# A feed-forward block whose first product is made by one level of Strassen's scheme

## The chip, the cores and the metric

The kernel runs on the 8 NeuronCores of one Trainium2 chip. Each core does one of 8 sequences of 4096 tokens by itself; nothing passes between the cores. The metric is the time of the slowest core in device microseconds. Each core has five engines with instruction streams of their own that wait for each other through semaphores: TensorE (PE in the profile; its weight loads are PEld), VectorE (DVE), ScalarE (ACT), GpSimd (POOL) and SyncE (SP), which here only issues DMA transfers.

## The reference

One layer: an attention part without a softmax over tokens, then a feed-forward part with ternary weights, each behind a layer norm. x is [8, 4096, 1024].

```python
# attention part, on layernorm(x), itself normed once more
h = silu(normed @ W_hidden + b_hidden); v, gate = h[..., :2048], h[..., 2048:]
qk = silu(normed @ W_qk + b_qk);  q, k = qk * gamma[0] + beta[0], qk * gamma[1] + beta[1]
attn = softmax(einsum('bid,biD->bdD', q, k) / 4096)          # 2048 x 2048, per sequence
x1 = x + layernorm(x) + ((v * attn.sum(-1)) * gate) @ W_out + b_out
# feed-forward part
scale = mean(|W|);  T(W) = clip(round(W / scale), -1, 1)     # for W1 [4096, 1024] and W2 [1024, 4096]
y = layernorm(x1)
out = x1 + gelu(y @ T(W1).T + b1) @ T(W2).T + b2
```

## The kernel before

A core goes through these stages. (1) Both norms and the q/k projection; the 4096 x 2048 result stays in the big SBUF tile `qk`. (2) The 2048 x 2048 product of q and k over all tokens, with its softmax sums. (3) The attention output, in 8 groups (0 to 7) of 512 tokens. In each group TensorE makes 16 *hidden tiles* (numbers 0 to 127 over all groups), each 2 x 8 matmuls of 512 columns (L1001): v and gate. ScalarE takes a Silu of both (L855), VectorE multiplies them (the *gated product*, L670), and when the 16 are done TensorE makes the 8 halves of the group's output rows (L1027, 16 matmuls each). VectorE adds the residual and takes the second norm's statistics (L687 to L697), GpSimd makes the factors (L496, L500), ScalarE scales (L870), GpSimd stores y and x1 to DRAM (L503, L504).

The weights of the feed-forward part are made ternary beside stage 3. VectorE quantises 64 pieces of 128 x 1024 in two instructions each, a compare (L707) and a select that writes fp8 (L719), at the hidden tiles 66 to 121, in the program's order between the gated products (the table `QUANT_AT`: 8 pieces in 7 tiles). The second matrix is needed in Strassen's form: of its four quarters two go to DRAM as they are and five sums of two quarters are made by GpSimd (L485, 5 x 128x512 for each of 16 steps `a`) and stored by SP (L368). Before, pieces of the second matrix land by turns in two buffers (`w2b` and a part of `csum`), and the first matrix is written straight to its place in SBUF, where it stays. A piece's buffer is written again only when its sums are made and stored.

(4) The feed-forward part, in 8 groups of 512 tokens. The first product is plain: 32 tiles of 128 features, 8 matmuls each (L1044), in four PSUM banks, with a Gelu by ScalarE (L903). VectorE makes the sums of h that Strassen's form of the second product wants (L777); the second product has 14 products of 16 matmuls a group (L1065); VectorE adds each to one or two output rows in SBUF (L791), which SP loaded as x1 (L419, L428) and GpSimd raised by the bias (L519). At the start of this stage GpSimd issues 8 loads of 896 KB, the second matrix with its sums (L511), and SP the bias row (L417) and the first four rows of x1.

The order on each engine is the order in which the code below is written; there is no scheduler. Each wait stands in the engine's own stream, so whatever is written behind a wait on that engine waits too. Each of SP, GpSimd and ScalarE has a DMA queue of its own.

## Time and profile before

| | us |
|---|---|
| median of 3 runs (2087.33 to 2311.61) | 2087.52 |
| the profiled execution, its own time | 2088.49 |
| its span on the slowest core | 2086.9 |
| TensorE busy | 2010.5 (96%) |
| VectorE busy | 964.8 (46%) |
| ScalarE busy | 666.9 (32%) |
| GpSimd busy | 485.2 (23%) |

The span is the time between the first and the last instruction of the slowest core; the execution's own time has 1.6 us more around it. An engine is busy while one of its instructions runs; a row's "idle ahead" is the time that it stood before it, with the instruction that ended this. Matmuls overlap, so the duration of one (379 ns) is longer than the distance between two (some 216 ns). "x5" in a row in order of time means five such instructions merged; its duration is then from the start of the first to the end of the last.

### The profile page before, as it was taken

The page shows a single profiled execution, that of the slowest core. Times are in us where ns is not written, and L with a number is a line of the kernel's source. Part 1 is how long each engine was busy: PE and PEld are TensorE (multiplying, and loading weights), DVE is VectorE, ACT ScalarE, POOL GpSimd, SP SyncE. Part 2 cuts the span into 40 slices and gives each one's busy share as a digit, 9 for nine tenths or more (in the row PEclk, how much of TensorE's full clock was granted, in tenths as well). Part 3 has the DMA queues.
Part 4 walks back from the last instruction along what each step waited for, and adds up shares of the span by engine and source line. Part 5 has one row for each costly group of instructions (what it writes and reads, how often), then busy time and mean ns, then how long its engine had stood idle before and what let it go on. Part 6 is the DMA issues. An engine that isn't in the chain of part 4 may idle for free.

```text
span 2086.9 us, 27982 instructions; the slowest of 8 cores (2075.2 to 2086.9 us)
## 1 busy us (share of the span) xinstructions
PE 2010.5 (96%) x9658; PEld 942.0 (45%) x9658; DVE 964.8 (46%) x1454; ACT 666.9 (32%) x1011; POOL 485.2 (23%) x461
## 2 busy tenths in 40 slices
PE   3999999999889999999988999999999999999999
PEld 1444444555534444444433444444444444444444
DVE  4478823457943313277979652323232313131313
ACT  1566631112434574532423324030303030303030
POOL 4677730000001101034445433000000000000000
PEclk9999999999999999999999999999999999999999
DMA  9323322242169676365756648113121313130301
GB/s 177 108 81 116 108 62 41 41 61 61 31 196 285 213 234 196 94 203 180 210 187 205 172 117 243 43 38 69 33 71 31 71 31 71 31 76 26 81 21 41
DMA packets 99128, 227.37 MB, mean 109 GB/s; under 512 B 41264, under 2 KB 49584, under 8 KB 96688
## 3 DMA queue, kind: packets, MB, share of 16 engines
q1 hardware_dynamic: 57408, 171.99, 27.4%
q0 software_dynamic: 15232, 45.10, 8.9%
q10 hardware_dynamic: 26352, 8.50, 2.8%
q8 instruction: 81, 1.33, 0.3%
q14 instruction: 55, 0.45, 0.1%
HBM read 172.08 MB, written 57.67 MB: 110 GB/s over the span
## 4 chain that ended last, share of the span: by engine, by line
PE 85%; DVE 6%; DMA 5%; issue 3%; ACT 0%; DVEq 0%; POOL 0%; SPq 0%; ACTq 0%; POOLq 0%
PE psum L1044 21%; PE psum L1065 19%; PE psum L1001 14%; PE psum L1027 10%; PE psum L935 10%; PE psum L949 10%; DMA qk<-wout 2%; DMA wa<-wqk 1%; DVE nrow L707 1%; DMA qk<-w 1%; DMA gb<-w 1%; DVE qk L649 1%; DVE qk L652 1%; DVE sm L655 1%; PE psum L924 1%
## 5 line engine op out<-in xcount | busy, mean ns | idle before, releaser
L1001 PE MATMUL psum<-nt,qk 128*128 128x512 bf16 x2048 | 446.1, 380 | 7.4 <-ACT brep L855 4.8
L1044 PE MATMUL psum<-nt,qk 128*128 128x512 bf16 x2048 | 443.5, 379 | 0.7 <-ACT wa L903 0.7
L903 ACT ACTIVATE wa<-psum,pp 128x512 bf16<-128x512 f32 x256 | 175.5, 687 | 599.8 <-PE psum L1044 599.8
L1001 PEld LDWEIGHTS psum<-nt,qk 128*128 128x128 bf16 x2048 | 200.7, 98 | 250.5 <-issue 11.3
L1044 PEld LDWEIGHTS psum<-nt,qk 128*128 128x128 fp8e4 x2048 | 200.3, 98 | 242.6 <-issue 1.2
L777 DVE TENSOR_TENSOR qk<-wa 128x512 bf16<-128x512 bf16 x256 | 90.9, 427 | 356.5 <-ACT wa L903 356.5
L935 PE MATMUL psum<-wa,nt 128*128 128x512 bf16 x1024 | 232.8, 386 | 20.9 <-DMA wa<-wqk 14.3
L1027 PE MATMUL psum<-wa,qk 128*128 128x512 bf16 x1024 | 229.7, 386 | 17.2 <-DVE qk L670 15.9
L949 PE MATMUL psum<-qk 128*128 128x512 bf16 (+3 forms) x1280 | 241.4, 351 | 0.9 <-ACT qk L818 0.9
L855 ACT ACTIVATE brep<-psum,pp 128x512 bf16<-128x512 f32 x248 | 169.6, 686 | 196.7 <-PE psum L1001 193.8
L1065 PE MATMUL psum<-qk 128*128 128x512 fp8e4 x1024 | 223.6, 379 | 0.0
L519 POOL TENSOR_TENSOR xs<-xs,brep 128x1024 f32<-128x1024 f32 x24 | 56.9, 2382 | 649.8 <-DMA xs<-x_h 649.8
L791 DVE TENSOR_TENSOR xs<-xs,psum 128x512 f32<-128x512 f32 x144 | 94.6, 685 | 199.9 <-PE psum L1065 199.9
L949 PEld LDWEIGHTS psum<-qk 128*128 128x128 bf16 x1280 | 125.7, 99 | 112.8 <-issue 4.9
L469 POOL TENSOR_TENSOR csum<-csum,qk 128x512 f32<-128x512 f32 x124 | 152.7, 1232 | 62.2 <-ACT qk L818 57.5
L1027 PEld LDWEIGHTS psum<-wa,qk 128*128 128x128 bf16 x1024 | 101.6, 99 | 144.0 <-issue 27.9
L935 PEld LDWEIGHTS psum<-wa,nt 128*128 128x128 bf16 x1024 | 99.8, 99 | 139.7 <-issue 30.0
L1065 PEld LDWEIGHTS psum<-qk 128*128 128x128 bf16 x1024 | 100.2, 98 | 120.8
L670 DVE TENSOR_TENSOR qk<-brep 128x512 bf16<-128x512 bf16 x124 | 69.3, 559 | 160.7 <-ACT brep L855 160.7
L496 POOL TENSOR_TENSOR rs<-pin,half 128x1 f32<-128x1 f32 x32 | 39.4, 1230 | 393.9 <-DVE pin L697 393.9
L1065 PE MATMUL psum<-qk,wa 128*128 128x512 fp8e4 x512 | 113.1, 379 | 0.0
L818 ACT ACTIVATE qk<-psum 128x512 bf16<-128x512 f32 x128 | 76.4, 597 | 97.7 <-PE psum L935 97.5
(96 smaller groups left out, 1463.6 us busy)
## 6 DMA issues: line engine op xcount, KB each, us to landing
qk<-w SPq DMA_DIRECT2D x107, 512.0 KB, 5.5
xs<-x SPq DMA_DIRECT2D x64, 512.0 KB, 4.2
x_h<-xs POOLq DMA_DIRECT2D x32, 512.0 KB, 5.2
xs<-x_h SPq DMA_DIRECT2D x24, 512.0 KB, 5.0
out<-xs SPq DMA_DIRECT2D x24, 512.0 KB, 3.3
gb<-w SPq DMA_DIRECT2D x21, 512.0 KB, 5.2
nt_h<-nt SPq DMA_DIRECT2D x8, 1024.0 KB, 4.3
qk<-whid POOLq DMA_DIRECT2D x16, 512.0 KB, 8.1
```

The costliest lines, as they stand in the source:

```text
L469: g.tensor_tensor(out=dst, in0=dst, in1=src, op=ALU.add).then_inc(s_cs, 1)
L777: v.tensor_tensor(out=dst.rearrange("p (j m) -> p j m", m=128), in0=hblock(c0, pair, 4 * q, 4 * q + 4), in1=hblock(c1, pair, 4 * q, 4 * q ...
L791: v.tensor_tensor(out=x1, in0=x1, in1=bank(4 + (7 * pair + m) % 4), op=ALU.add if sign > 0 else ALU.subtract).then_inc(s_o, 1)
L818: a.activation(out=blocks(4 * n, 4 * n + 4, t), in_=bank(k % PRJ_BANKS).rearrange("p (j m) -> p j m", m=128), func=AF.Silu).then_inc(s_qk, 1)
L855: a.activation(out=vg(k, h), in_=bank((2 * k + h) % 4), func=AF.Silu, bias=bhid_pp[:, 16 * h + j:16 * h + j + 1]).then_inc(s_vg, 1)
L903: a.activation(out=h_sb[j], in_=bank(k % 4), func=AF.Gelu, bias=fb1_pp[:, j:j + 1]).then_inc(s_h, 1)
L935: mm = p.matmul(bank(k % PRJ_BANKS), nt4[:, (t // 4) % 2, c, (t % 4) * 128:(t % 4 + 1) * 128], wqk_sb[c][:, n * 512:(n + 1) * 512], start= ...
L949: mm = p.matmul(bank(k % 4, (b1 - b0) * 128), qk4[:, i, t, :], blocks(b0, b1, t), start=(t == 0), stop=(t == NT - 1))
L1001: mm = p.matmul(bank((2 * k + h) % 4), whid_sb[c][:, (16 * h + j) * 128:(16 * h + j + 1) * 128], nt4[:, g % 2, c, :], start=(c == 0), stop ...
L1027: mm = p.matmul(bank(4 + m % 4), a_sb[j][:, (t % 4) * 128:(t % 4 + 1) * 128], wout_sb[j][:, n * 512:(n + 1) * 512], start=(j == 0), stop=( ...
L1044: mm = p.matmul(bank(k % 4), w1q_sb[c][:, j * 128:(j + 1) * 128], nt4[:, g % 2, c, :], start=(c == 0), stop=(c == 7))
L1065: mm = p.matmul(bank(4 + n % 4), left, w2c[:, j, w, :], start=(j == 0), stop=(j == 15))
```

## The change

The first product takes Strassen's form too: for 1024 tokens at a time (4 groups G) and 256 features in two halves (64 *blocks* B, 16 a group), seven products of 4 matmuls each in place of eight. A product is a quarter of the weights, or a sum of two, times a quarter of y, or a sum of two. Four PSUM banks serve a block, by turns the lower and the upper four. The first four products of a block start the four banks; the last three are added into banks 0, 1 and 2, after ScalarE has copied the first content of these to SBUF (`take`). GpSimd combines the three copies, VectorE adds the banks to them, ScalarE takes four Gelus, two from PSUM and two from SBUF.

The first matrix no longer stays in SBUF. Its pieces go through one buffer (`w1blk`), GpSimd makes five sums a step, ScalarE copies the two quarters that are used as they are, and SP stores a quarter of the matrix at a time, four transfers of 448 KB. In the feed-forward part SP loads the 448 KB of a block into one of two buffers. The second matrix has one buffer (`w2blk`) in place of two. The pieces come in the order: two of the first matrix, two of the second. The sums of y are made by GpSimd, for the first group between the last four tiles of stage 3, for the others beside the second product. The sums of h are made by VectorE in part during the first product, in part beside the second.

```diff
+FIRST = [(0, 3, ("block", 0), True), (1, 0, ("sum", 0), True), (2, 2, ("sum", 1), True),
+         (3, 6, ("sum", 2), True), (0, 1, ("sum", 3), False), (1, 4, ("block", 3), False),
+         (2, 5, ("sum", 4), False)]
...
@@ SP @@
+                def store_w1(q):
+                    sp.wait_ge(s_w1c, 20 * (q + 1))
+                    sp.wait_ge(s_w1k, 8 * (q + 1))
+                    for j in range(4):
+                        sp.dma_start(out=w1_h[4 * q + j],
+                                     in_=w1st[:, j].rearrange("p s c m -> p (s c m)")
+                                     ).then_inc(s_w1st, 16)
...
-                            if i % 4 == 2 and i >= 6:
+                            if i % 4 == 0 and i >= 4:
                                 store_w2(i // 4 - 1)
+                            if i % 16 == 1 and i >= 17:
+                                store_w1(i // 16 - 1)
...
+                def load_w1(n):
+                    if n >= 2:
+                        sp.wait_ge(s_f1, 7 * (n - 1))
+                    if n < 64:
+                        sp.dma_start(out=w1ring[n % 2].rearrange("p s c m -> p (s c m)"),
+                                     in_=w1_h[n % 16]).then_inc(s_w1l[n % 2], 16)
...
@@ GpSimd @@
+                def sums_of_w1(a):
+                    g.wait_ge(s_q2, 4 * a + 2)
+                    if a % 4 == 0 and a:
+                        g.wait_ge(s_w1st, 16 * a)
+                    ...
+                    for n, (c0, c1, sign) in enumerate(W1SUMS):
+                        g.tensor_tensor(out=w1st[:, :, n + 2, a % 4, :], in0=blk[c0], in1=blk[c1],
+                                        op=ALU.add if sign > 0 else ALU.subtract, saturate=False
+                                        ).then_inc(s_w1c, 1)
...
+                    if t >= 28:
+                        sums_of_y(0, 5 * (t - 28), 5 * (t - 27))
...
+                        g.wait_ge(s_ev, 3 * n + 2)
+                        g.tensor_tensor(out=s3, in0=s3, in1=s2, op=ALU.subtract).then_inc(s_et, 1)
+                        g.wait_ge(s_ev, 3 * n + 3)
+                        g.wait_ge(s_et, 2 * n + 1)
+                        g.tensor_tensor(out=s1, in0=s1, in1=s3, op=ALU.add).then_inc(s_et, 1)
@@ VectorE @@
-                        if a >= 2:
-                            v.wait_ge(s_w2c, 5 * (a - 1))
-                            v.wait_ge(s_w2st[a % 2], 48 * (a // 2))
+                    dst = (w1blk, w2blk)[m][:, h * 1024:(h + 1) * 1024]
+                    if pr and h == 0:
+                        if m == 0:
+                            v.wait_ge(s_w1c, 5 * pr)
+                            v.wait_ge(s_w1k, 2 * pr)
+                        else:
+                            v.wait_ge(s_w2c, 5 * pr)
+                            v.wait_ge(s_w2st[(pr - 1) % 2], 48 * ((pr - 1) // 2 + 1))
...
+                        v.wait_ge(s_f1, 7 * B + 5)
+                        v.wait_ge(s_et, 2 * B + 2)
+                        v.tensor_tensor(out=c11, in0=c11, in1=bank(base), op=ALU.add
+                                        ).then_inc(s_d, 1)
+                        v.wait_ge(s_f1, 7 * B + 6)
+                        v.wait_ge(s_d, 4 * B + 1)
+                        v.tensor_tensor(out=c11, in0=c11, in1=bank(base + 1), op=ALU.subtract
+                                        ).then_inc(s_d, 1)
...
@@ ScalarE @@
+                            if a1 % 4 == 0 and a1:
+                                a.wait_ge(s_w1st, 16 * a1)
+                            for s, c in ((0, 0), (1, 3)):
+                                a.copy(w1st[:, :, s, a1 % 4, :], ...).then_inc(s_w1k, 1)
...
+                        take(B, 0, 0)
+                        take(B, 1, 1)
+                        if b:
+                            gelu(B - 1, 2)
+                            gelu(B - 1, 3)
+                        take(B, 2, 2)
+                        gelu(B, 0)
+                        gelu(B, 1)
@@ TensorE @@
+                        p.wait_ge(s_w1l[B % 2], 16 * (B // 2 + 1))
+                        for m, (x, slot, (kind, i), first) in enumerate(FIRST):
+                            if first:
+                                ...
+                            else:
+                                p.wait_ge(s_ev, 3 * B + x + 1)
+                            ...
+                            for c in range(4):
+                                mm = p.matmul(bank(4 * (B % 2) + x), w1ring[B % 2][:, slot, c, :],
+                                              right[:, c * 512:(c + 1) * 512],
+                                              start=(first and c == 0), stop=(c == 3), ...)
```

On GpSimd, group 5 of stage 3 (`rs`, `ra`: the norm's factors; `csum<-w2b` and `csum<-csum`: sums of the second matrix) stood before:

```order
L485 TENSOR_TENSOR csum<-w2b 128x512 x5
L485 TENSOR_TENSOR csum<-csum 128x512 x5
L485 TENSOR_TENSOR csum<-w2b 128x512 x5
L485 TENSOR_TENSOR csum<-csum 128x512 x5
L485 TENSOR_TENSOR csum<-w2b 128x512 x5
L496 TENSOR_TENSOR rs<-pin,half 128x1
L500 TENSOR_TENSOR ra<-pin,rs 128x1
L503 DMA y_h<-gb 128x1024
L504 DMA x_h<-xs 128x1024
```

and in that group it has now (`qk<-w2b`: sums of the first matrix, from its one buffer):

```order
L550 TENSOR_TENSOR qk<-w2b 128x4x128 x5
L560 TENSOR_TENSOR csum<-csum 128x512 x5
L550 TENSOR_TENSOR qk<-w2b 128x4x128 x5
L560 TENSOR_TENSOR csum<-csum 128x512 x5
L550 TENSOR_TENSOR qk<-w2b 128x4x128 x5
L560 TENSOR_TENSOR csum<-csum 128x512 x5
L550 TENSOR_TENSOR qk<-w2b 128x4x128 x5
L560 TENSOR_TENSOR csum<-csum 128x512 x5
L550 TENSOR_TENSOR qk<-w2b 128x4x128 x5
L593 TENSOR_TENSOR rs<-pin,half 128x1
L597 TENSOR_TENSOR ra<-pin,rs 128x1
```

Each step's sums of the second matrix now have those of the first ahead of them, and the norm's factors stand behind them all.

On SP, from the end of stage 3 on, before:

```order
L382 DMA xs<-x 128x1024
L368 DMA w_h<-csum 128x512 x2
L368 DMA w_h<-csum 128x2560
L375 DMA_TRANSPOSE nt<-y_h 128x8x128 x4
L417 DMA brep<-fb 128x1024
L419 DMA xs<-x_h 128x1024 x3
L419 DMA brep<-x_h 128x1024
L424 DMA out<-xs 128x1024 x2
```

and now (`csum<-w_h`: a block's weights; `w_h<-qk`: a quarter of the first matrix):

```order
L412 DMA w_h<-qk 128x3584 x4
L405 DMA w_h<-csum 128x512 x2
L405 DMA w_h<-csum 128x2560
L428 DMA xs<-x 128x1024
L466 DMA csum<-w_h 128x3584 x2
L477 DMA brep<-fb 128x1024
L479 DMA xs<-x_h 128x1024 x3
L479 DMA brep<-x_h 128x1024
L466 DMA csum<-w_h 128x3584 x16
L487 DMA out<-xs 128x1024 x2
```

The weights of two blocks are asked for ahead of the bias row and the rows of x1, those of all others behind them.

On ScalarE, one block of a group, as it stands now (`gb<-psum`, `nrow<-psum`: copies; the others are Gelus; before there were only Gelus of PSUM):

```order
L1056 COPY gb<-psum 128x512 x2
L1069 ACTIVATE qk<-gb,pp 128x512
L1069 ACTIVATE wa<-gb,pp 128x512
L1056 COPY nrow<-psum 128x512
L1069 ACTIVATE qk<-psum,pp 128x512
L1069 ACTIVATE wa<-psum,pp 128x512
```

The third copy of a block stands behind the two Gelus from SBUF that end the block before.

## Rows read from the trace of the kernel before

**Rows 1.** The page, part 4: the chain of waits by engine.
```profile
PE 85%; DVE 6%; DMA 5%; issue 3%; ACT 0%; DVEq 0%; POOL 0%; SPq 0%; ACTq 0%; POOLq 0%
```

**Rows 2.** TensorE, 880 to 1253 us: waits; in order of time (start, duration, wait ahead).
```profile
PE psum L1027 <- DVE qk L670: 15.9, 5, 7.2
...
985.64 55.42 PE L1001 MATMUL psum<-nt,qk 128*128 128x512 bf16 x256
1051.45 26.79 PE L1027 MATMUL psum<-wa,qk 128*128 128x512 bf16 x113 [7.16 <-DVE qk L670]
1225.57 27.79 PE L1027 MATMUL psum<-wa,qk 128*128 128x512 bf16 x128
```

**Rows 3.** Groups by line: busy us, mean ns, idle ahead; the first feed-forward product.
```profile
L1044 PE MATMUL psum<-nt,qk 128*128 128x512 bf16 x2048 | 443.5, 379 | 0.7 <-ACT wa L903 0.7
```

**Rows 4.** GpSimd in order of time: five sums for each of three fours.
```profile
961.81 5.30 POOL L485 TENSOR_TENSOR csum<-csum 128x512 fp8e4<-128x512 fp8e4 x5 [6.34 <-DVE csum L719]
1000.20 7.09 POOL L485 TENSOR_TENSOR csum<-w2b 128x512 fp8e4<-128x512 fp8e4 x5 [3.61 <-DVE w2b L719]
1014.49 8.27 POOL L485 TENSOR_TENSOR csum<-csum 128x512 fp8e4<-128x512 fp8e4 x5 [7.19 <-DVE csum L719]
```

**Rows 5.** VectorE in order of time, with and without GpSimd's sums beside it.
```profile
997.38 0.42 DVE L670 TENSOR_TENSOR qk<-brep 128x512 bf16<-128x512 bf16 x1
997.71 0.75 DVE L707 TENSOR_SCALAR nrow<-qk,wmean 128x1024 bf16<-128x1024 f32 x1
998.70 1.28 DVE L719 SCALAR_TENSOR_TENSOR w2b<-qk,wmean,nrow 128x1024 fp8e4<-128x1024 f32 x1 [0.24 <-DVE nrow L707]
1005.03 1.31 DVE L670 TENSOR_TENSOR qk<-brep 128x512 bf16<-128x512 bf16 x1
1014.65 1.59 DVE L707 TENSOR_SCALAR nrow<-qk,wmean 128x1024 bf16<-128x1024 f32 x1
1016.35 1.93 DVE L719 SCALAR_TENSOR_TENSOR qk<-qk,wmean,nrow 128x1024 fp8e4<-128x1024 f32 x1
```

**Rows 6.** SP's stores of the sums, their landing (L368); other transfers: KB, landing us.
```profile
1012.25 0.85 SPq L368 DMA_DIRECT2D w_h<-w2b  x2
1013.15 0.42 SPq L368 DMA_DIRECT2D w_h<-csum  x1
...
DMA to landing us min/median/max: 3.2/5.1/8.7
...
nt_h<-nt SPq DMA_DIRECT2D x8, 1024.0 KB, 4.3
...
nt<-nt_h SPq DMA_DIRECT2D x2, 1024.0 KB, 8.0
```

**Rows 7.** GpSimd, then SP, at the start of the feed-forward stage.
```profile
1256.53 0.56 POOL L496 TENSOR_TENSOR rs<-pin,half 128x1 f32<-128x1 f32 x1 [2.00 <-DVE pin L697]
1260.49 5.70 POOL L511 DMA_DIRECT2D qk<-w_h  x8
1295.81 2.35 POOL L519 TENSOR_TENSOR brep<-brep 128x1024 f32<-128x1024 f32 x1 [2.06 <-DMA brep<-x_h]
...
1264.52 0.34 SPq L417 DMA_DIRECT2D brep<-fb  x1
```

**Rows 8.** ScalarE, VectorE, GpSimd: forms that a block of the change uses; a Silu.
```profile
1260.12 2.42 ACT L903 ACTIVATE wa<-psum,pp 128x512 bf16<-128x512 f32 x4
...
L842 ACT COPY wa<-psum 128x512 f32<-128x512 f32 x13 | 7.6, 585 | 83.4 <-PE psum L949 83.4
...
1351.15 1.29 DVE L791 TENSOR_TENSOR xs<-xs,psum 128x512 f32<-128x512 f32 x2 [2.17 <-PE psum L1065]
...
204.67 1.16 POOL L469 TENSOR_TENSOR csum<-csum,qk 128x512 f32<-128x512 f32 x1 [0.97 <-ACT qk L818]
...
943.62 0.69 ACT L855 ACTIVATE brep<-psum,pp 128x512 bf16<-128x512 f32 x1 [1.04 <-PE psum L1001]
```

**Rows 9.** Landing of x1's rows (L428, 512 KB each).
```profile
DMA to landing us min/median/max: 3.9/5.3/6.7
```

318 lines of the change are left out of this document (215 added, 103 removed).

## Prediction

> **What bounds the kernel now.** I read the chain of waits first: 85% of it is TensorE's own work [rows 1], so a change pays only if it shortens TensorE's work and puts no wait in its place. Then TensorE's order of time, for where it already waits. In the quantising stage (groups 4 to 7 of the attention output) it runs the 256 hidden matmuls of a group in 55.4 us without a gap and then waits for VectorE's gated product, 15.9 us in five waits, the longest 7.2 [rows 2]: VectorE is late there already. The feed-forward stage has one wait of 0.7 us and else matmuls at 443.5 / 2048 = 216.6 ns [rows 3]. Last I read what VectorE, GpSimd and the queues do in the stages that the change loads: [rows 4 to 9].
>
> **The change, part by part.** *Matmuls.* The first product falls from 2048 to 64 blocks x 28 = 1792 matmuls of 512 columns: 256 x 216.6 ns = **-55.4 us**, if TensorE stays the bound of each block (28 x 0.2166 = 6.06 us).
>
> *The ring of a block.* It may not stay so. TensorE's seventh product waits for ScalarE's third copy. That copy stands behind the last two Gelus of the block before, and those behind the first two, which wait for VectorE, which waits for GpSimd's addition, which waits for the third copy of that block. One turn of this ring: GpSimd's addition 1.16; VectorE's first two additions, the second waiting for the first, 2 x 0.69 + 0.1; ScalarE's Gelu, copy, copy, Gelu, Gelu, copy. Four Gelus back to back took 2.42, so (2.42 - 0.69) / 3 = 0.58 apart; a copy is 0.10 shorter, so 0.48, the last one in full 0.585: 3 x 0.58 + 2 x 0.48 + 0.585 = 3.29 [rows 8]. Three hand-overs at 0.2 each, as from VectorE's end at 999.98 to GpSimd at 1000.20 [rows 4, 5]. Sum 1.16 + 1.48 + 3.29 + 0.6 = 6.5 us, above 6.06. 64 x 0.45 = 29 us, less about 2 us of slack at the start of each of four groups (the first copies come well ahead of their products): +20. So the first product gives **-35 us**. Bounds: -55 if the hand-overs are hidden; +10 if GpSimd's addition stretches as its sums do next to VectorE (7.09 to 8.27 against 5.30 for five [rows 4]), which makes the turn some 7.1 us. I take the middle since VectorE's additions read PSUM, and next to such work (after 961.81) five sums took only 5.30.
>
> *Quantising.* Call four pieces (A0, A1 of the first matrix, B0, B1 of the second) a four. Now GpSimd makes ten sums for a four, not five, and one buffer for each matrix takes the place of two for the second: B0 waits until the sums of the B before are made and their stores have landed. Fours end now every 1014.49 - 1000.20 = 14.3 us, against 3.5 x 55.4 / 16 = 12.1 us in which TensorE uses up the same 3.5 hidden tiles [rows 2, 4]; that is why VectorE is late. GpSimd and VectorE slow each other: five sums take 5.30 us alone and 7.09 to 8.27 next to quantising; VectorE's compare takes 0.75 alone and 1.59 next to sums, its select 1.28 and 1.93, its gated product 0.42 and 1.31 [rows 4, 5]. The new turn, from B1 of one four to the next: five sums next to VectorE 7.7; meanwhile A0 and A1 at 2 x 3.6 with two gated products fit in some 9; two short stores issued in 0.9 and the long one 5.1 to its landing [rows 6], 6.0; then B0's select 1.28, B1's 0.75 + 0.24 + 1.28, two gated products, in all 4.3 (the A sums fall into the wait for the stores); hand-overs 0.3. 7.7 + 6.0 + 4.3 + 0.3 = 18.3 us, 4.0 more than now. In group 4 three turns, and 4.8 for the first four (its B pieces now run next to the A sums): +17. In group 5 GpSimd's and ScalarE's first step also waits for the store of a quarter of the first matrix, four transfers of 448 KB: 1024 KB took 4.3 us in the best stretch and 8.0 in this one [rows 6], so 7.5 to 14, taken as 11. The first B sums start some 23.4 us after the first gated product (A0, A1 4.8; store 11; A sums 7.4) in place of about 10: +13.4, and three turns 12: +26. In group 6 three turns and the third quarter's store near its end, 12 + 11 or so: +24. In group 7 six tiles without pieces follow and VectorE catches up: 0. Together **+67 us**, all of it TensorE's wait for the gated product, since VectorE already ends last there. Bounds: 15 (no slow-down, stores at 3.2, which leaves the turn near 14 and only the quarter stores) and 105 (stores at 8.7, sums at 8.27).
>
> The Trainium skill (SBUF — State Buffer, section Who interferes with whom) says that a VectorE instruction with two SBUF inputs, or in a two-port mode, and a GpSimd instruction that reads SBUF shut each other out whole, the second waiting for the first. The rows show both stretched, neither stopped for the other's whole length; by the rule the times of the two would add, which is the third rival below.
>
> *The start of the feed-forward stage.* Let H be the end of the last hidden product, 1225.6 [rows 2]. Before, GpSimd's last tile begins at H+30.9 and its eight loads of the second matrix at H+34.9, 4.0 later [rows 7]. Now five sums of y (5.3, as the sums alone [rows 4]) stand ahead of each of the last four tiles. GpSimd needs 5.3 + 4.0 = 9.3 a tile where TensorE delivers one in 32 x 0.2166 = 6.9. First tile at about H+10, done H+14; three more: H+41.9. ScalarE's first copy stands behind the last tile's normalisation, so TensorE, which starts at H+27.8 and reaches the fifth product at H+31.3, stands until about H+41. Worse follows. From H+41.9 the 7.3 MB of the second matrix load; SP's bias row and four rows of x1, 2.6 MB, wait for the last tile's store; and only behind these in SP's order stands the load of the third block's weights. Before, the same 10 MB were in at 1295.8, when GpSimd's addition could start on the row issued last, 35.3 us after their start [rows 7]. So the rows are in at H+77 and the block's 448 KB, at 10 MB / 35.3 us, at H+79. TensorE would have wanted it at 27.8 + 2 x 6.06 = H+39.9. **+39 us**. Bounds: 10 (the copy's wait alone, if the weights overtake the rows) and 50 (GpSimd's sums stretched to 7.7).
>
> *At nothing.* ScalarE's two copies of a four (0.6 each) lie in the 1.04 us that it idles ahead of every Silu [rows 8]; the transposed loads moved into groups 4 and 5 stand in SP's queue ahead of work that is not due. The sums of later groups' y, 20 x 1.16 to 1.65 = 23 to 33 us on GpSimd, lie beside 97 us of second product, behind row additions that end about 64 us into it: without that cover at most 10 us, three times. VectorE there has 12 additions and 5 sums of 2048 columns a pair of tiles, about 15 us of 24. Each block's weights are asked for when the block two earlier ends, 6.06 us ahead; 512 KB landed in 3.9, 5.3 and 6.7 us at least, at the median and at most [rows 9], mostly two transfers at a time, so 448 KB alone need 3.5 to 4.6.
>
> **Sum.** The profiled execution took 2088.5 us (span 2086.9), 1.0 above the median of the runs. 2088.5 - 35 + 67 + 39 = 2159.5, say **2160 us**.
>
> **Rivals.**
> 1. *VectorE keeps its turn* (faster). Place: B0's wait for the stores. It decides at a turn of 14.3 us: if the stores land while A0 and A1 are still being quantised, no gated product is later than now. For it: stores landed in 3.2 us at best [rows 6]. Against: ten sums for five next to a VectorE that is late with five. With the start at its lower bound and the ring hidden: 2088.5 - 55 + 10 = 2043.
> 2. *Half of it* (same). The turn grows to 15 or 16 us only (+20), the first product gives -45 and the start +35: 2098. For it: the two engines stretch less while VectorE stands.
> 3. *The two engines add up* (slower still). VectorE alone per four 4 x (0.75 + 1.28) + 3.5 x 0.42 = 9.6, ten sums alone 10.6: 20.2 a turn, 1.9 above 18.3, nine turns: 2160 + 17 = 2177, and the ring at its slow bound beside it, +25: 2202. Against: the rows show overlap.
> 4. *The weights of a block come late.* At the longest landing, 6.7, with issue and hand-over 7.2 us a block, 0.7 over the ring, 64 times: 2205. Against: the queue is otherwise empty then.
>
> **Chances.** Forecast, 2130 to 2195: 0.54. Rival 1: 0.09. Rival 2: 0.18. Rival 3: 0.13. Rival 4: 0.06. A measurement of this kernel tells 2% (42 us) from no change. So faster 0.09, within 2% 0.18, slower 0.73. The range that leaves out rival 1, part of rival 2 and the far ends: 2095 to 2210.
>
> **What would show it.** Right: TensorE's waits for the gated product at the starts of output groups 4, 5, 6 grow from 16 us to some 80; GpSimd's fp8 sums double in number and one four follows the next by 18 us; in the first feed-forward group TensorE stands for a DMA ahead of its third block, some 30 us; later blocks follow each other by 6.5 us with a short stop ahead of the seventh product, for ScalarE. Wrong: blocks at 6.06 us (the ring is hidden), fours at 14 us (rival 1), 20 us (rival 3), stops ahead of each block's first product for a DMA (rival 4), or a third block that starts right behind the second.

## The result, and the profile after

The changed kernel takes 2191.64 us, median of four runs (2188.92 to 2195.39), against 2087.43 for the kernel before on the same chip: ratio 1.0503, 95% interval 1.0479 to 1.0526. It is slower by 104 us; 2160 was forecast, with a range from 2095 to 2210. Its profiled execution has a span of 2192.2 us on core 1, the core that was also the slowest before.

The page of the changed kernel, part 1 (busy time of the engines) and part 4 (the chain of waits by engine), to be held against [rows 1]:

```profile
PE 1992.1 (91%) x9402; PEld 915.0 (42%) x9402; DVE 1197.2 (55%) x1530; ACT 763.6 (35%) x1235; POOL 860.6 (39%) x749
...
PE 67%; DVE 8%; DMA 7%; POOL 6%; ACT 6%; issue 5%; SPq 1%; DVEq 0%; ACTq 0%; POOLq 0%
```

TensorE's share of the chain fell from 85% to 67%: the time went into waits for all the others, not for one of them. Where, the busy times by stretch tell. Each row is one output group (4, 5, 6, 7) from TensorE's first hidden product to the next group's; columns: the stretch and its length, then busy us (and instructions) of TensorE, its weight loads, VectorE, ScalarE, GpSimd, then TensorE's mean granted clock. The changed kernel:

```profile
core 1: us, PE busy (x) PEld busy (x) DVE busy (x) ACT busy (x) POOL busy (x), PEclk, DMA share, GB/s
895.33:995.26 99.93, 86.31 (x388) 38.35 (x387) 81.28 (x85) 30.11 (x44) 68.15 (x57) 0.95 0.62 171
995.26:1120.36 125.10, 93.68 (x385) 39.70 (x384) 83.68 (x84) 29.58 (x45) 67.04 (x58) 0.85 0.67 169
1120.36:1246.21 125.85, 91.78 (x385) 39.08 (x384) 90.83 (x86) 30.48 (x45) 77.44 (x65) 0.86 0.53 173
1246.21:1338.67 92.46, 85.40 (x386) 38.01 (x385) 69.85 (x69) 27.95 (x41) 63.46 (x56) 0.96 0.42 141
sum 443.34, PE 357.17 PEld 155.14 DVE 325.65 ACT 118.12 POOL 276.08; mean PE 89.29 PEld 38.78 DVE 81.41 ACT 29.53 POOL 69.02
```

and the kernel before, same four groups:

```profile
898.33:985.64 87.31, 85.03 (x388) 38.22 (x387) 66.19 (x85) 26.83 (x36) 38.37 (x36) 0.98 0.58 184
985.64:1078.08 92.44, 85.28 (x386) 38.08 (x385) 74.85 (x86) 26.75 (x36) 41.50 (x36) 0.96 0.66 201
1078.08:1170.31 92.23, 85.66 (x385) 38.05 (x384) 75.70 (x84) 26.75 (x36) 46.56 (x41) 0.96 0.59 185
...
sum 354.87, PE 338.85 PEld 151.95 DVE 269.56 ACT 107.08 POOL 157.23; mean PE 84.71 PEld 37.99 DVE 67.39 ACT 26.77 POOL 39.31
```

These four groups lost 443.3 - 354.9 = 88.5 us. Three things are to be seen. GpSimd's work grew by 118.9 us, which is what the change adds. VectorE's grew by 56.1 us with about the same number of instructions (324 against 325): they took longer. TensorE's grew by 18.3 us, also with the same instructions: in groups 5 and 6 its mean granted clock was 0.85 and 0.86, where it had been 0.96. TensorE's waits in the four groups (views of waits: what waited, for what, us, times, longest):

```profile
PE psum L1183 <- ACT brep L990: 53.0, 12, 11.6
PE psum L1209 <- DVE qk L783: 33.2, 5, 17.0
```

86.2 us, against 15.9 [rows 2]: +70.3, and with the 18.3 of slower matmuls 88.6, all of the loss. Only 33.2 of it is the wait for the gated product that was forecast; the larger part is for ScalarE's Silu in the middle of the hidden products.

The feed-forward stage takes 849.6 us on core 1 from its first product to its last, 19.8 more than before (829.8). TensorE in order of time at its start, and three rows from its middle:

```profile
1339.53 2.75 PE L1240 MATMUL psum<-nt,csum 128*128 128x512 bf16 x12
1355.80 1.86 PE L1240 MATMUL psum<-nt,csum 128*128 128x512 bf16 x4 [13.52 <-ACT gb L1056]
...
1381.88 1.86 PE L1240 MATMUL psum<-nt,csum 128*128 128x512 bf16 x4 [17.15 <-ACT w2b L1056]
...
1395.14 1.86 PE L1240 MATMUL psum<-qk,csum 128*128 128x512 bf16 x4 [8.86 <-DMA csum<-w_h]
...
1432.57 1.03 PE L1240 MATMUL psum<-qk,csum 128*128 128x512 bf16 x4
1433.89 1.89 PE L1240 MATMUL psum<-qk,csum 128*128 128x512 bf16 x8 [0.30 <-ACT gb L1056]
...
1439.07 1.03 PE L1240 MATMUL psum<-qk,csum 128*128 128x512 bf16 x4
```

The start has three stops, 39.5 us in all, and right behind each of them four matmuls take 1.86 us in place of 1.03 (granted clock from 1381.9 to 1383.7 us: 0.50, the lower of its two levels, 1.2 GHz). Then a block follows the one before by 1439.07 - 1432.57 = 6.50 us, with a stop of 0.30 ahead of the seventh product, for ScalarE's third copy. Behind the first group the other three take 103.2 us each; 16 blocks of 28 matmuls at 216.6 ns [rows 3] would be 97.0.

In some sessions on the chip one or both dies ran slower for a while, the kernel before too, so five of the runs below have no ratio, and the stages of every run are read on the cores whose group 1 took the usual 82.9 us (all eight of the changed kernel, at least two of every other).

### The profile page after: what moved, and what is told of

It reads as the page before. It is cut to its first block, busy times and chain, and to the rows that moved or that the text cites. A ratio compares the mean times of both kernels' runs of the same rounds, so it can differ in the third digit from the quotient of the medians.

```text
span 2192.2 us, 29366 instructions; the slowest of 8 cores (2170.4 to 2192.2 us)
## 1 busy us (share of the span) xinstructions
PE 1992.1 (91%) x9402; PEld 915.0 (42%) x9402; DVE 1197.2 (55%) x1530; ACT 763.6 (35%) x1235; POOL 860.6 (39%) x749
## 3 DMA queue, kind: packets, MB, share of 16 engines
q1 hardware_dynamic: 73024, 208.69, 30.3%
## 4 chain that ended last, share of the span: by engine, by line
PE 67%; DVE 8%; DMA 7%; POOL 6%; ACT 6%; issue 5%; SPq 1%; DVEq 0%; ACTq 0%; POOLq 0%
PE psum L1268 17%; PE psum L1183 11%; PE psum L1240 11%; PE psum L1131 10%; PE psum L1117 9%; PE psum L1209 8%; POOL csum L560 3%; ACT qk L1069 2%; ACT wa L1069 2%; DVE nrow L819 1%; DMA w_h<-qk 1%; DMA csum<-w_h 1%; DMA xs<-x 1%; DMA qk<-w 1%; POOL gb L627 1%
## 5 line engine op out<-in xcount | busy, mean ns | idle before, releaser
L1183 PE MATMUL psum<-nt,qk 128*128 128x512 bf16 x2048 | 463.8, 389 | 60.4 <-ACT brep L990 57.7
L1268 PE MATMUL psum<-qk 128*128 128x512 fp8e4 x1536 | 334.1, 379 | 0.0
L1240 PE MATMUL psum<-nt,csum 128*128 128x512 bf16 x1024 | 236.4, 382 | 30.9 <-ACT w2b L1056 17.4
L1209 PE MATMUL psum<-wa,qk 128*128 128x512 bf16 x1024 | 230.1, 387 | 33.2 <-DVE qk L783 33.2
L1268 PEld LDWEIGHTS psum<-qk 128*128 128x128 bf16 x1536 | 150.0, 98 | 181.3 <-issue 1.0
L1240 PE MATMUL psum<-qk,csum 128*128 128x512 bf16 x768 | 188.7, 384 | 23.5 <-DMA csum<-w_h 8.9
L783 DVE TENSOR_TENSOR qk<-brep 128x512 bf16<-128x512 bf16 x124 | 86.8, 701 | 172.4 <-ACT brep L990 172.3
L1056 ACT COPY gb<-psum 128x512 f32<-128x512 f32 x128 | 72.6, 592 | 295.8 <-PE psum L1240 295.8
L1131 PEld LDWEIGHTS psum<-qk 128*128 128x128 bf16 x1280 | 125.5, 99 | 112.6 <-issue 4.6
L1240 PEld LDWEIGHTS psum<-nt,csum 128*128 128x128 fp8e4 x1024 | 97.5, 98 | 158.9 <-issue 51.1
L550 POOL TENSOR_TENSOR qk<-w2b 128x512 fp8e4<-128x512 fp8e4 x80 | 110.8, 1415 | 49.2 <-DMA w_h<-qk 27.0
L1240 PEld LDWEIGHTS psum<-qk,csum 128*128 128x128 fp8e4 x768 | 72.2, 98 | 129.2 <-issue 53.1
```

The costliest lines, as they stand in the source:

```text
L550: g.tensor_tensor(out=w1st[:, :, n + 2, a % 4, :], in0=blk[c0], in1=blk[c1], op=ALU.add if sign > 0 else ALU.subtract, saturate=False).the ...
L783: v.tensor_mul(a_sb[k % 16], vg(k, 0), vg(k, 1)).then_inc(s_a, 1)
L1131: mm = p.matmul(bank(k % 4, (b1 - b0) * 128), qk4[:, i, t, :], blocks(b0, b1, t), start=(t == 0), stop=(t == NT - 1))
L1183: mm = p.matmul(bank((2 * k + h) % 4), whid_sb[c][:, (16 * h + j) * 128:(16 * h + j + 1) * 128], nt4[:, g % 2, c, :], start=(c == 0), stop ...
L1209: mm = p.matmul(bank(4 + m % 4), a_sb[j][:, (t % 4) * 128:(t % 4 + 1) * 128], wout_sb[j][:, n * 512:(n + 1) * 512], start=(j == 0), stop=( ...
L1240: mm = p.matmul(bank(4 * (B % 2) + x), w1ring[B % 2][:, slot, c, :], right[:, c * 512:(c + 1) * 512], start=(first and c == 0), stop=(c == 3),
```

## Experiments

All comparisons of stages below are medians over cores of a profiled execution. "Groups 4 to 7" is from the first hidden product of group 4 to the first feed-forward product, "feed-forward" from there to the last matmul, "first" the first of its four first-product groups and "later" the mean of the other three (for the kernel before: its eight shorter groups).

| kernel | group 4 | 5 | 6 | 7 | groups 4 to 7 | first | later | feed-forward | ratio to before |
|---|---|---|---|---|---|---|---|---|---|
| before | 86.5 | 92.4 | 92.2 | 82.9 | 353.8 | 56.1 | 55.3 | 829.8 | 1 |
| changed | 100.2 | 122.2 | 120.5 | 92.2 | 436.0 | 145.8 | 103.1 | 846.8 | 1.0503 |
| third copy first | 101.1 | 122.7 | 121.0 | 92.2 | 437.6 | 143.2 | 98.0 | 829.3 | none |
| weights first | 101.4 | 123.3 | 122.5 | 92.2 | 440.0 | 130.1 | 103.1 | 831.2 | 1.0411 |
| later copies | 101.2 | 120.4 | 111.1 | 85.6 | 418.3 | 146.0 | 103.1 | 847.1 | 1.0387 |
| quarter of the sums | 93.9 | 113.0 | 109.1 | 87.8 | 404.7 | 148.3 | 103.0 | 849.1 | 1.0337 |
| later copies + two buffers | 100.6 | 116.7 | 107.1 | 85.6 | 410.7 | 145.7 | 103.0 | 846.0 | none |
| later copies + second quarter | 101.9 | 110.2 | 107.0 | 86.0 | 405.3 | 146.3 | 103.1 | 847.5 | none |
| later copies + Sign | 97.9 | 119.5 | 105.9 | 90.0 | 415.2 | 146.2 | 103.2 | 847.0 | none |
| five edits | 100.7 | 109.5 | 107.3 | 85.2 | 402.5 | 119.7 | 98.0 | 804.5 | 1.0141 |
| seven edits | 90.3 | 106.3 | 103.6 | 92.2 | 392.3 | 112.9 | 98.0 | 798.7 | 1.0045 |
| seven edits, sums on VectorE | 91.3 | 106.6 | 98.7 | 88.9 | 385.6 | 111.9 | 98.0 | 797.4 | none |
| five edits, quarter of the sums | 97.3 | 101.9 | 95.8 | 82.9 | 378.2 | 118.0 | 97.9 | 803.3 | 1.0006 |
| before + Sign | 83.0 | 83.3 | 84.7 | 82.9 | 334.1 | 56.1 | 55.3 | 829.8 | 0.9905 |

### The ring of a block: third copy first

```diff
                     if B >= 2 and i == 0:
                         a.wait_ge(s_et, 2 * (B - 2) + 1)
+                        a.wait_ge(s_h, 4 * (B - 1))
...
                         take(B, 0, 0)
                         take(B, 1, 1)
+                        take(B, 2, 2)
                         if b:
                             gelu(B - 1, 2)
                             gelu(B - 1, 3)
-                        take(B, 2, 2)
```

> ScalarE takes the third product of a block out of PSUM before the last two Gelus of the block before, not after them (and it waits, for nothing in practice, for Gelus of two blocks earlier); nothing else changes. Theory (a block takes 6.50 us, not the 6.06 of its 28 matmuls, because the seventh product waits for that third copy, which stands in ScalarE's queue behind two Gelus that wait for VectorE): blocks come at 6.06 to 6.10 us, the first-product groups after the first fall from 103.2 to 97 to 98 us each, and the time falls by 20 to 25 us, a ratio of 1.038 to 1.041. Rival (the ring closes over GpSimd's two and VectorE's four additions, whatever ScalarE's order): blocks stay at 6.4 to 6.5 us and the ratio above 1.047.

Measured: the later first-product groups fall from 103.1 to 98.0 us, the stage from 846.8 to 829.3, by 17.5 (20 to 25 were expected). TensorE in order of time (core 3), the fifth product of one block and of the block two later:

```profile
1428.78 1.02 PE L1241 MATMUL psum<-nt,csum 128*128 128x512 bf16 x4 [0.21 <-ACT gb L1057]
...
1441.35 1.02 PE L1241 MATMUL psum<-nt,csum 128*128 128x512 bf16 x4 [0.23 <-ACT gb L1057]
```

Two blocks now take 1441.35 - 1428.78 = 12.57 us where they took 13.0, and 28 matmuls each would be 12.1; a stop of 0.2 is left in every second block, ahead of the fifth product, for the first copy. So a block takes 6.29 us, not the 6.06 to 6.10 of the theory. It was ScalarE's order, as the forecast's ring had it, and most of it goes with one moved line.

### The start of the stage: weights first

```diff
-                sp.dma_start(out=fb2row, in_=fb2_d.partition_broadcast(128)).then_inc(s_rows, 16)
-                for t in range(4):
-                    sp.dma_start(out=xo[t], in_=rows(x1_h, t)).then_inc(s_xo[t], 16)
                 for G in range(4):
                     for b in range(16):
                         load_w1(16 * G + b + 2)
+                        if G == 0 and b == 3:
...
+                            sp.dma_start(out=fb2row, in_=fb2_d.partition_broadcast(128)
+                                         ).then_inc(s_rows, 16)
+                            for t in range(4):
+                                sp.dma_start(out=xo[t], in_=rows(x1_h, t)).then_inc(s_xo[t], 16)
...
-                g.wait_ge(s_rows, 32)
...
+                        if n == 6:
+                            g.wait_ge(s_rows, 32)
...
+                        if n < 8:
+                            load_w2(n)
```

> At the start of the feed-forward stage the bias row and the four rows of x1 are loaded after the sixth block of first-matrix weights has been ordered, GpSimd waits for the bias row only at block 6, and it orders the eight pieces of the second matrix one after each of the blocks 0 to 7, not all eight at once. Theory (the start is lost to those transfers: 17.15 us of TensorE wait by way of GpSimd and 8.86 us for the third block's weights): both waits go, the 13.5 us behind the last second-norm output stays, the stage's first group falls from 148.4 to 118 to 123 us and the time by 25 to 30 us, to 2162 to 2167. Rival (the block weights and the second matrix meet in the DMA engines anyway, or the second matrix now lands late for the second product): some other wait of 10 us or more takes their place and the time falls by less than 15 us.

Measured: the first group falls from 145.8 to 130.1, the stage by 15.6 us, the ratio to 1.0411 (1.038 to 1.0443). TensorE's waits in the first group (core 1):

```profile
PE psum L1245 <- ACT gb L1061: 15.3, 7, 13.5
PE psum L1245 <- DMA csum<-w_h: 8.9, 1, 8.9
```

The wait of 17.15 by way of GpSimd is gone, the 13.5 stays, and an equal wait of 8.9 for a block's weights now stands ahead of the seventh block, not the third: the first block whose weights SP orders behind the bias row and the rows of x1, while the second matrix loads too. Half the theory (its 118 to 123 us for the group are missed), half its rival. In the five edits below the same loads are ordered one by one between blocks; there that wait is 1.6 and the first group, with the third copy first as well, 119.7:

```profile
PE psum L1252 <- ACT gb L1068: 16.5, 3, 13.5
PE psum L1252 <- DMA csum<-w_h: 1.6, 1, 1.6
```

### The quantising groups: ScalarE's copies later

```diff
-                        n = QUANT_AT[4 * a1 + 1]
-                        if k == (n if n % 16 == 15 else n + 1):
+                        if k == (QUANT_AT + [122])[4 * a1 + 4]:
```

> ScalarE makes its two copies of a four of first-matrix pieces one four later in its order (just before VectorE overwrites the pieces, long after it has written them), so that no Silu stands behind a copy that waits. Theory A (the copies' place costs TensorE its lead: ScalarE waited 89.2 us in 12 waits for VectorE ahead of Silus): TensorE's 57.7 us of waits for ScalarE's Silus fall to under 30, group 7 goes back from 92.5 to about 84 us, groups 4 to 7 together fall from 443 by 15 to 30 us, and the time to 2162 to 2177. Theory B (a turn of four pieces is set by VectorE and GpSimd alone, and TensorE is held by VectorE's gated product in any order): the waits move from Silus to the gated product, the turns stay at 18 to 19 us, and the time falls by less than 8 us.

Measured: groups 4 to 7 fall by 17.7 us, group 7 from 92.2 to 85.6, the ratio to 1.0387 (1.0362 to 1.0412). TensorE's waits in the four groups (core 1):

```profile
PE psum L1208 <- DVE qk L783: 45.8, 12, 7.7
PE psum L1182 <- ACT brep L990: 26.0, 7, 7.6
```

The waits for Silus halved, from 53.0 to 26.0, and the waits for the gated product grew from 33.2 to 45.8. Theory A holds in its numbers, B in its direction: the copies' place cost 18 us, and behind it VectorE is still late.

### Two buffers for the second matrix, a place for the second quarter

Both on top of the later copies. Two buffers:

```diff
-        w1blk, w2blk = w2b[:], csum.bitcast(F8)[:, 5120:7168]
+        w1blk = w2b[:]
+        w2blk = [csum.bitcast(F8)[:, 5120:7168], qk[:, 39936:40960].bitcast(F8)]
...
-                            v.wait_ge(s_w2c, 5 * pr)
-                            v.wait_ge(s_w2st[(pr - 1) % 2], 48 * ((pr - 1) // 2 + 1))
+                            v.wait_ge(s_w2c, 5 * (pr - 1))
+                            v.wait_ge(s_w2st[pr % 2], 48 * (pr // 2))
```

> On top of the later copies (ratio 1.0387, groups 4 to 7 together 415 to 423 us on the cores of the first die): the second matrix's pieces alternate between two buffers again, as before the change, so that VectorE waits for the stores and sums of two fours ago. Theory (the one buffer was the fault: VectorE waited 21.8 us in 12 waits for the stores to land): groups 4 to 7 fall by 10 to 20 us and the ratio to 1.029 to 1.034. Rival (those waits lie beside GpSimd's sums, and GpSimd's and VectorE's work in one turn sets its length): less than 5 us.

Measured: 410.7 us, 7.6 less; VectorE's waits for those stores are gone. Less than the theory's 10, more than the rival's 5: not settled by this run alone.

The second quarter:

```diff
-        w1st = qk[:, 32768:39936].bitcast(F8).rearrange("p (j s c m) -> p j s c m", j=4, s=7, c=4)
+        w1st = [qk[:, o:o + 7168].bitcast(F8).rearrange("p (j s c m) -> p j s c m", j=4, s=7, c=4)
+                for o in (32768, 40960, 32768, 32768)]
...
-                    if a % 4 == 0 and a:
-                        g.wait_ge(s_w1st, 16 * a)
+                    if a in (8, 12):
+                        g.wait_ge(s_w1st, 64 if a == 8 else 192)
```

> On top of the later copies: the second quarter of the first matrix's blocks is written to a place of its own, so that only the fourth quarter still waits for an earlier quarter's store; the transposed loads of y go to groups 6 and 7. Theory (the quarter stores cost the quantising groups their time where a quarter begins: GpSimd waited 42.9 us in 3 waits and ScalarE 33.9 in 2 for them, VectorE 20.6 in 2 behind GpSimd): group 5 falls from about 120 to 108 us or less, groups 4 to 7 together by 12 to 25 us, the ratio to 1.027 to 1.033. Rival (after a quarter's start GpSimd and VectorE make the lost time up only by what TensorE's lead allows, and the turns stay at 18 us all the same): less than 6 us, group 5 above 115.

Measured: 405.3, 13.0 less, and group 5 from 120.4 to 110.2. The theory's total holds; its 108 for group 5 is missed by 2. Two of the three waits for a quarter's store are taken out here, and together they cost about what the forecast took for one of them (11), mostly in group 5. The transposed loads of y moved in the same run; what they alone are worth was not measured.

### Less work on the two engines: a quarter of the sums, Sign on ScalarE

A quarter of the sums, on the changed kernel as it is; the kernel leaves out three quarters of each sum's columns, which GpSimd fills with zeros once (4.4 us):

```diff
-                        g.tensor_tensor(out=w1st[:, :, n + 2, a % 4, :], in0=blk[c0], in1=blk[c1],
+                        g.tensor_tensor(out=w1st[:, 0:1, n + 2, a % 4, :],
+                                        in0=blk[c0][:, 0:1], in1=blk[c1][:, 0:1],
```

> GpSimd computes only a quarter of the columns of the five sums of first-matrix pieces (the other three quarters are filled with zeros once, so the output is not the reference's); waits, copies, stores and loads stay. Theory (the quantising groups are longer because GpSimd's sums run beside VectorE's quantising and each slows the other): the first-matrix sums fall from 5 x 1.4 to about 5 x 0.45 us a turn, the mean turn from 18.6 to 14 to 15.5 us, groups 4 to 6 together from 351 by 40 to 65 us, and the time to 2127 to 2152. Rival (the turns are set by the waits for stores and ScalarE's copies, and the sums lie beside them): turns stay above 17 us and the time falls by less than 15 us.

Measured: groups 4 to 6 fall from 342.9 to 316.0, by 27 us, the ratio to 1.0337 (1.031 to 1.0365): less than the theory's 40, more than the rival's 15. The turns of group 5 fell from 18.6 to 15.9 us, just above the theory's 14 to 15.5. By line (mean ns of one behind the busy time; core 1, groups 4 to 7), first the sums, then VectorE's compare and gated product:

```profile
L555 POOL TENSOR_TENSOR qk<-w2b 128x128 fp8e4<-128x128 fp8e4 x80 | 43.8, 577 | 61.3 <-DVE w2b L836 31.6 <-DMA w_h<-qk 29.7
...
L825 DVE TENSOR_SCALAR nrow<-qk,wmean 128x1024 bf16<-128x1024 f32 x43 | 45.6, 1061 | 8.9 <-DMA qk<-w 8.3
L789 DVE TENSOR_TENSOR qk<-brep 128x512 bf16<-128x512 bf16 x64 | 45.5, 712 | 41.8 <-ACT brep L996 41.7
```

The same three rows in the changed kernel, and VectorE's two in the kernel before:

```profile
L550 POOL TENSOR_TENSOR qk<-w2b 128x512 fp8e4<-128x512 fp8e4 x80 | 110.8, 1415 | 49.2 <-DMA w_h<-qk 27.0 <-DVE w2b L830 22.1
...
L819 DVE TENSOR_SCALAR nrow<-qk,wmean 128x1024 bf16<-128x1024 f32 x43 | 60.8, 1413 | 4.9 <-DMA qk<-w 4.2
L783 DVE TENSOR_TENSOR qk<-brep 128x512 bf16<-128x512 bf16 x64 | 61.3, 961 | 38.0 <-ACT brep L990 38.0
```

```profile
L707 DVE TENSOR_SCALAR nrow<-qk,wmean 128x1024 bf16<-128x1024 f32 x43 | 44.6, 1038 | 1.8 <-DMA qk<-w 1.2
L670 DVE TENSOR_TENSOR qk<-brep 128x512 bf16<-128x512 bf16 x64 | 43.8, 686 | 26.4 <-ACT brep L855 26.4
```

This is the shown part: with the sums down to a quarter of their columns, these instructions of VectorE are as short as before the change (1061 and 712 ns against 1038 and 686; with all columns 1413 and 961). GpSimd's new sums are what lengthened them. The groups did not follow all the way. Waits are still in this kernel (29.7 us of GpSimd's idle time is for the quarter stores), but that they hold the rest is argued here, not shown; the last but one experiment takes them out too.

Sign on ScalarE, on top of the later copies: VectorE's compare (its first operation on a piece) becomes ScalarE's Sign(w + t), and the select takes the minimum.

```diff
-                    v.tensor_scalar(out=wtmp, in0=quantst[i % 3], scalar1=wmean[:, 4 + m:5 + m],
-                                    scalar2=None, op0=ALU.is_lt).then_inc(s_q1, 1)
+                    a.activation(out=wtmp[i % 3], in_=quantst[i % 3], func=AF.Sign,
+                                 bias=wmean[:, 2 + m:3 + m]).then_inc(s_q1, 1)
...
-                                           in1=wtmp, op0=ALU.is_gt, op1=ALU.subtract,
+                                           in1=wtmp[i % 3], op0=ALU.is_gt, op1=ALU.min,
```

> On top of the later copies: VectorE's compare of each piece with the lower threshold is replaced by ScalarE's Sign of the piece plus the threshold, and VectorE's second operation takes the minimum of the two, so VectorE does one operation on a piece and not two; ScalarE's results go to three buffers. Theory (a turn of four pieces is as long as VectorE's eight operations and GpSimd's ten sums, each drawn out by the other): VectorE's half is gone, the turn falls to 11 to 14 us, groups 4 to 7 together from 418 to 345 to 375 us, the ratio to 1.005 to 1.02. Rival (GpSimd's ten sums and the waits for stores hold the turn by themselves): groups 4 to 7 stay above 395 us, the ratio above 1.028.

Measured: 415.2, 3 us less at the median; the cores differ more than that (399.2 to 419.6, against 414.6 to 422.6 with the later copies alone). Every core stays above 395 us: the rival is right. VectorE's waits in the four groups (core 1, 402.5 us) show where the relief went:

```profile
DVE csum L825 <- DMA w_h<-csum: 58.6, 14, 5.9
DVE w2b L825 <- ACT qk L1029: 30.5, 13, 6.2
...
DVE w2b L825 <- POOL qk L550: 21.9, 2, 12.3
```

A VectorE with 90 us less to do (64 compares of 1.41) waits 111 us for the stores of the second matrix's sums, for ScalarE's copies and for GpSimd's sums. The waits and the shared work hide each other: taking away one shows the other.

### All five edits, seven edits

The five are the edits above without Sign and without the quarter of the sums; of the weights-first edit the form with loads one by one:

```diff
-                        if G == 0 and b == 3:
+                        if G == 0 and b == 1:
...
+                        if G == 0 and 2 <= b < 6:
+                            sp.dma_start(out=xo[b - 2], in_=rows(x1_h, b - 2)
+                                         ).then_inc(s_xo[b - 2], 16)
...
-                        if n < 8:
-                            load_w2(n)
+                        if n in (0, 1, 7, 8, 9, 10, 11, 12):
+                            load_w2(n if n < 2 else n - 5)
```

> Five edits at once, the changed kernel's work untouched: the later copies on ScalarE, two buffers for the second matrix's pieces, a second place for the first matrix's second quarter, the third copy of a block ahead of two Gelus, and the start of the feed-forward stage with the bias row, the four rows of x1 and the pieces of the second matrix ordered one by one between the blocks' weights. Theory (the loss over the kernel before is a sum of independent waits): groups 4 to 7 take 390 to 398 us (418 with the later copies alone, 10 less by the buffers, 14 by the quarter), the feed-forward stage 800 to 806 (848 less 20 and less 26), so the ratio is 1.003 to 1.012. Rival (the waits overlap, each shows the same shortage of VectorE and GpSimd in the turn): groups 4 to 7 stay above 405 us, the ratio above 1.015.

Measured: feed-forward 804.5 us, inside the theory's 800 to 806. Groups 4 to 7 402.5: between the theory's 398 and the rival's 405, so the two buffers and the second quarter do not add up (15.8 together, 7.6 and 13.0 apart). The ratio, 1.0141 (1.0121 to 1.0161), lies between the two as well.

Two more edits: Sign, and a start of the stage at which VectorE makes eight of the twenty sums of y, ScalarE copies the first block ahead of `second_scale(31)`, and the second block's copies go to `brep`:

```diff
                         take(B, 2, 2)
+                        if B == 0:
+                            second_scale(31)
...
+            if B == 1:
+                return [w2b.bitcast(F32)[:, :], brep[:, 0:512], brep[:, 512:1024]]
...
-                        sums_of_y(0, 5 * (t - 28), 5 * (t - 27))
+                        sums_of_y(0, 3 * (t - 28), 3 * (t - 27))
```

> The five edits and two more: ScalarE's Sign in place of VectorE's compare, and at the start of the feed-forward stage VectorE makes eight of the twenty sums of y, the copies of the first block go ahead of the last second-norm output on ScalarE, and the second block's copies to a place that no store still reads. Theory (with the waits gone, VectorE's eight operations beside GpSimd's ten sums set the turn): groups 4 to 7 fall by another 20 to 45 us to 350 to 375, the 13.5 us stop at the start falls to under 5, and the ratio is 0.975 to 0.993, faster than the kernel before. Rival (GpSimd's ten sums a turn hold it, as long as they run at 1.4 us): groups 4 to 7 stay above 380, the ratio 0.997 to 1.005.

Measured: groups 4 to 7 392.3, ratio 1.0045 (1.0026 to 1.0064): the rival. The start's stops fell from 13.5 to 7.1 us (4.9 for a sum of y, 2.2 for a copy), not under 5, the stage to 798.7. Groups 4 to 6 are 17.3 us shorter than with the five edits, but group 7 is 7.0 longer: a Sign there waits 8.1 us for the load of its piece, and with it the Silus behind it on ScalarE, so that TensorE stands for 6.9 (core 1). Sign has brought a new wait into ScalarE's order.

### The sums on VectorE

On the seven edits, the first matrix's five sums on VectorE, just before it overwrites the pieces (with the second matrix's stores two pieces later, and the copies ahead of the Signs of a slot):

```diff
+                            if i % 4 == 0 and i:
+                                sums_of_w1(i // 4 - 1)
                             quantise(i)
```

> On top of the seven edits (ratio 1.0045, groups 4 to 7 together 389 to 397 us): the first matrix's five sums of a four are made by VectorE, just before it overwrites the pieces, so GpSimd has five sums a turn and not ten; the second matrix's stores are ordered two pieces later and ScalarE's copies go ahead of the Signs of their slot. Theory (GpSimd's ten sums, 222 us of work in the 397 us of these groups, are what holds the turn, through SyncE's waits for them, the loads behind those waits and ScalarE's Signs behind the loads): groups 4 to 7 fall to 335 to 360 us and the ratio to 0.978 to 0.988. Rival (VectorE's own sums cost as much as GpSimd's 1.4 us, or VectorE is then as full as it was with its compare): groups 4 to 7 stay above 375 us and the ratio is 0.996 to 1.006.

Measured, on two cores: 382.7 and 388.4 us, some 7 less than with the seven edits, the other order included; above the rival's 375. What one such sum takes on VectorE (core 6; ns, least, median, most), and one moment of both engines in order of time, VectorE then GpSimd:

```profile
L825 DVE TENSOR_TENSOR qk<-w2b x80: 677/1578/1626, 912.7 to 1235.7; 128x512 fp8e4<-128x512 fp8e4 x80
...
996.93 7.61 DVE L825 TENSOR_TENSOR qk<-w2b 128x512 fp8e4<-128x512 fp8e4 x5
...
996.89 7.10 POOL L562 TENSOR_TENSOR csum<-csum 128x512 fp8e4<-128x512 fp8e4 x5 [3.77 <-DVE csum L841]
```

0.68 us by itself (17 of the 80, with nothing on GpSimd beside them, took 0.677 to 0.684), 1.58 at the median: in the moment shown five sums of the one engine and five of the other run side by side for 7.6 and 7.1 us, some 1.5 each.

### What is left: five edits with a quarter of the sums

The five edits, and in them

```diff
-                        g.tensor_tensor(out=w1st[a // 4][:, :, n + 2, a % 4, :], in0=blk[c0], in1=blk[c1],
+                        g.tensor_tensor(out=w1st[a // 4][:, 0:1, n + 2, a % 4, :],
+                                        in0=blk[c0][:, 0:1], in1=blk[c1][:, 0:1],
```

> The five edits that take the waits out (ratio 1.0141, groups 4 to 7 together 402 to 409 us, still 50 more than the kernel before), and in them GpSimd computes only a quarter of the columns of the first matrix's five sums (the rest is zeros, so the output is not the reference's). Theory (the rest of the loss is GpSimd's 80 new sums slowing VectorE: its compare went from 1.04 to 1.41 us, its gated product from 0.69 to 0.96): VectorE's compare goes back to 1.05 to 1.2 us and its gated product to 0.7 to 0.8, groups 4 to 7 fall by 35 to 50 us to 355 to 370, the ratio to 0.990 to 0.999. Rival (waits that the edits left, for the fourth quarter's store and for SyncE behind GpSimd's sums of the second matrix, hold the rest): groups 4 to 7 stay above 385 us and the ratio above 1.005.

Measured: 378.2 us, 24 less than with the five edits, between theory and rival; ratio 1.0006 (0.9996 to 1.0017). TensorE's waits, then by line (core 1, groups 4 to 7):

```profile
PE psum L1227 <- DVE qk L801: 29.8, 9, 7.7
PE psum L1201 <- ACT brep L1008: 3.4, 1, 3.4
...
L837 DVE TENSOR_SCALAR nrow<-qk,wmean 128x1024 bf16<-128x1024 f32 x43 | 46.5, 1082 | 12.3 <-DMA qk<-w 11.5
L801 DVE TENSOR_TENSOR qk<-brep 128x512 bf16<-128x512 bf16 x64 | 46.4, 726 | 22.1 <-ACT brep L1008 22.1
...
L562 POOL TENSOR_TENSOR qk<-w2b 128x128 fp8e4<-128x128 fp8e4 x80 | 58.8, 764 | 38.3 <-DVE w2b L848 24.7 <-DMA w_h<-qk 13.4
```

VectorE's gated products and the 43 compares shown are short again, as expected, and group 7 is back at 82.9. The other 21 compares came to 1512 ns at the mean, with two of 4.84 and 6.16 us among them. The sums are not gone, though: a quarter of the columns still takes 764 ns, and a wait for the fourth quarter's store is left (13.4 us of GpSimd). And this kernel has work of its own in group 4: GpSimd fills two places with zeros (9.2 us), and the compares beside that took 4.84 and 3.21 us, not 0.75.

### The same help for the kernel before

The lines of the Sign edit, in the kernel before:

```diff
...
-                                           in1=wtmp, op0=ALU.is_gt, op1=ALU.subtract,
+                                           in1=wtmp[i % 3], op0=ALU.is_gt, op1=ALU.min,
```

> The kernel before with Sign on ScalarE in place of VectorE's compare of each piece, nothing else; what the two kernels are worth is then seen with the same help. Theory (its groups 5 and 6 are 9 us longer than 82.9 each because VectorE's quantising meets GpSimd's sums): groups 4 to 7 together fall from 353 to 334 to 342 us and the ratio is 0.990 to 0.996. Rival (what holds them is the landing of stores and loads of the weights): within 3 us of the kernel before.

Measured: groups 4 to 7 334.1 us, ratio 0.9905 (0.9881 to 0.9929): about 20 us (1%) faster than the kernel before, and the lowest ratio of this study. TensorE's waits in the four groups (core 1) are down from 15.9 to 1.2:

```profile
PE psum L1008 <- ACT brep L850: 1.0, 2, 0.8
PE psum L1034 <- DVE qk L670: 0.2, 1, 0.2
```

Without the first matrix's sums and stores, Sign on ScalarE is worth 19.7 us; with them it was worth 3 on the later copies and 10 on the five edits.

## Why the prediction was right, and which of its steps were not

The direction and the size held, 2160 against 2191.6, inside the range; several steps did not. On core 1 the first product without its start gained 30.3 us (412.6 against 442.9; -35 was forecast), quantising cost 88.5 (+67), the start 45.2 (+39), the second product 4.8 (nothing), and the stages ahead were 3.0 shorter. Together that is 105.2, and the spans differ by 105.3. Every forecast term came out dearer than forecast, so no two errors cancelled in the total; inside the terms some did. The terms:

- **Matmuls, -55.4, and the ring, +20.** Right in kind, the ring 5 us short. Blocks come at 6.50 us as worked out, with the stop ahead of the seventh product for the third copy; the ring costs 4 x (103.2 - 97.0), some 25, for the 20 of the sum. That the ring is ScalarE's order is shown by the third copy first.
- **Quantising, +67.** Mis-sized: +88.5 on core 1, +82.2 by medians. By group +12.6, +32.7, +33.6, +9.6 against +17, +26, +24, 0. The waits grew by 70.3, near the 67, but not as said. "All of it TensorE's wait for the gated product" failed: 33.2 was expected as some 80, and 53.0 went to Silus. The turn itself came out as forecast (in group 5 the second matrix's sums start at 1029.2, 1046.9, 1067.0 and 1084.9, 18.6 us apart, against 18.3; 17.6 in groups 4 and 6), but by luck, as it is made of other parts: the stores landed in 1.9 at the median (last row below), not 5.1, and GpSimd's ten sums alone filled 14.3 of the 17.7 us from 1029.2 to 1046.9 (first three rows below). In group 5 the first such sums came 29.4 us after the first gated product, not 23.4: ScalarE's copy waited for a quarter's store (fourth row), behind it stood a second-norm output, behind that GpSimd's stores of y, and behind them its sums.

```profile
1029.24 7.36 POOL L560 TENSOR_TENSOR csum<-csum 128x512 fp8e4<-128x512 fp8e4 x5 [2.15 <-DVE csum L830]
1037.83 6.96 POOL L550 TENSOR_TENSOR qk<-w2b 128x512 fp8e4<-128x512 fp8e4 x5 [1.23 <-DVE w2b L830]
1046.93 5.30 POOL L560 TENSOR_TENSOR csum<-csum 128x512 fp8e4<-128x512 fp8e4 x5 [2.15 <-DVE csum L830]
...
1017.81 1.14 ACT L1023 COPY qk<-w2b 128x512 fp8e4<-128x512 fp8e4 x2 [14.69 <-DMA w_h<-qk]
...
DMA to landing us min/median/max: 1.5/1.9/6.2
```

- **The clock.** Not in the sum at all, and the largest omission: 18.3 us of longer matmuls in groups 4 to 7 and 5.7 at the start of the feed-forward stage (45.2 for the start against 39.5 of stops). A stop was priced at its length; rows of 1.86 for 1.03 us stand behind each of the three stops at the start.
- **The start, +39.** Its waits, 39.5, are right in sum and in the first stop (13.5; some 10 were expected). That the sum of the rest came out is luck: one stop of some 30 for a DMA ahead of the third block was forecast, and there were two. Of the first of these, 17.15, the place was not named: GpSimd's first addition stood behind its wait for the bias row, so block 1's copy stopped TensorE before the third block's weights did (8.9). Weights first shows both: the one goes with GpSimd's wait, the other moves with the rows.
- **At nothing.** That ScalarE's two copies lie in its idle time failed: they wait in order for VectorE, ahead of Silus, and their place cost 17.7 us, 6.6 of them in group 7, where 0 was forecast. The second-product groups lost 4.8 us, 3.6 of them in four stops for the last Gelu, where no loss was forecast. The sums of later y and the weights of a block (448 KB landed in 3.3 at the median) were hidden, as said.
- **Rivals.** The first two needed turns of 14 to 16 us: not seen. The fourth, late weights of blocks: not seen past the start. The third, that the two engines' times add up, is partly right. Mean compare and gated product grew by 36% and 40%, and at worst VectorE stood for the whole of GpSimd's five sums, here in order of time (VectorE, then GpSimd), first in the changed kernel, then in the kernel before:

```profile
1021.68 5.96 DVE L819 TENSOR_SCALAR nrow<-qk,wmean 128x1024 bf16<-128x1024 f32 x1
...
1021.79 5.29 POOL L550 TENSOR_TENSOR qk<-w2b 128x512 fp8e4<-128x512 fp8e4 x5
...
1089.49 4.86 DVE L670 TENSOR_TENSOR qk<-brep 128x512 bf16<-128x512 bf16 x1 [0.97 <-ACT brep L855]
...
1088.76 5.30 POOL L485 TENSOR_TENSOR csum<-w2b 128x512 fp8e4<-128x512 fp8e4 x5
```

A compare that takes 0.75 alone [rows 5] took 5.96, and in the kernel before a gated product that takes 0.42 alone took 4.86: it began 0.73 us after the first of five sums and ended 0.29 after the last. So the forecast's "neither stopped for the other's whole length" failed, and the trace it was read from held the contrary, outside the rows chosen. Yet the forecast's turn of 18.3, not the rival's 20.2, is near the 18.6 measured.

The Trainium skill (SBUF — State Buffer, section Who interferes with whom) has the one that comes second wait for the other's whole instruction. The row of the kernel before agrees, over five instructions on end; in the changed kernel's row the compare begins 0.11 us ahead of the first sum, so it shows the length of the wait and not who came second.

**The account of groups 4 to 7**, from 436.0 down: copies' place 17.7; buffer and quarter 15.8; three quarters of the columns of the new sums 24.3; which leaves 378.2. In another order the steps would weigh otherwise: the same three quarters were worth 31.3 on the changed kernel as it is. Of the last 24.4 us to the kernel before's 353.8, core 1 (23.0) shows 17.3 as longer waits of TensorE (33.2 against 15.9, 29.8 of it for the gated product) and 5.6 as longer matmuls (344.5 us busy against 338.9). What is behind these waits was not taken apart. In that kernel stand the remaining quarter of the sums (58.8 us of GpSimd), the copies themselves, the fourth quarter's store and the two fills with zeros; which of them holds how much stays open.

## What to carry to other kernels

A scheme that saves the bounding engine 55 us of products has to be priced with its sums, in the stage where they run: here 80 sums on GpSimd made VectorE, which was already late, 56 us longer, and the stage they run beside lost more than the products gained. Whether an engine with nothing else to do could make them for less, no run shows. A copy "in idle time" on an engine that works in order costs what stands behind it, so ask what it waits for, not how long it takes. And price a stop of TensorE with the slower matmuls behind it; here that was a fifth of the loss in the quantising groups.

## What the runs showed of the hardware

- A compare of 128 x 1024 on VectorE took from 0.74 to 5.96 us, a gated product from 0.41 to 6.04, by what GpSimd did beside it (changed kernel, core 1).
- A sum of 128 x 512 fp8 took VectorE 0.68 us alone and 1.58 at the median, GpSimd 1.08 at least; moving the sums to VectorE, with two changes of order, gained some 7 us of the 392. A quarter of the columns still took GpSimd 577 to 764 ns at the mean.
- TensorE's mean granted clock over a group fell to 0.85 where it stood still for 31 of 125 us in waits of up to 11.6, and was 0.95 where it stood for 14 of 100.
